# Two sorted-expert blocks cut into parts of four pairs, with GpSimd's row transfers held to two under way

## The edit

Both blocks are cut into parts (4, 4), which makes 80 units in each. Every scatter and every gather waits until the transfer two before it has landed: the transfers of a row's first and second slot signal on two semaphores. The pairs of a part are placed earlier and 6 units apart as before. The adding of epsilon moves from GpSimd to VectorE, and behind the units the order of the pairs' steps changes.

```diff
-    turn_of_pair = [(first_group[part_of_pair[i] + 1] + 1) * GROUP + 6 * (i - first_pair[part_of_pair[i]])
+    turn_of_pair = [first_group[part_of_pair[i] + 1] * GROUP + 12 + 6 * (i - first_pair[part_of_pair[i]])
...
-        sorted_in = [sem(f"sorted_in{p}") for p in PARTS]
+        sorted_in = [sem(f"sorted_in{k}") for k in range(2)]
...
-            sp.wait_ge(sorted_in[0], 16 * 2 * PT * parts[0])
+            sp.wait_ge(sorted_in[0], 16 * PT * first_pair[1])
+            sp.wait_ge(sorted_in[1], 16 * PT * first_pair[1])
...
                 for k in range(2):
+                    if t > 0:
+                        pool.wait_ge(sorted_in[k], 16 * t)
                     pool.indirect_dma_start(rows_dram[part][:, :], ..., core.normed[:, t, :], None)
-                            .then_inc(sorted_in[part], 16)
+                            .then_inc(sorted_in[k], 16)
...
+            def gather(i, rows):
+                for n in rows:
+                    k, t = n % 2, i * PT + n // 2
+                    if t > 0:
+                        pool.wait_ge(found_in[k], 16 * t)
+                    pool.indirect_dma_start(found[:, k, t, :], None, ...).then_inc(found_in[k], 16)
...
+                if i - 1 in after_units:
+                    gather(i, range(0, 2))
+                    if i - 2 in after_units:
+                        tail.of_x.power_shifted(pool, i - 2)
+                    gather(i, range(2, 6))
+                    tail.of_branch.power_shifted(pool, i - 1)
+                    gather(i, range(6, 8))
+                    continue
...
             for i in after_units:
                 stream(i)
+                moments(i)
+                fresh(i)
                 if i + 1 < PAIRS:
                     mix(i + 1)
-                moments(i)
-                fresh(i)
...
-            sorted_moe(core, "moe0", ..., (3, 3, 2), True, True)
+            sorted_moe(core, "moe0", ..., (4, 4), True, True)
...
-            sorted_moe(core, "moe2", ..., (1, 3, 2, 2), False, False)
+            sorted_moe(core, "moe2", ..., (4, 4), False, False)
```

More of the change, by code:

```diff
@@ L75, in __init__, with find_shifted, power_shifted @@
         self.rstd_ready = core.sem(f"{name}_rstd_ready")
+    def find_shifted(self, dve, row_of, shift):
+        for r in range(self.rows):
+            dve.bn_stats(self.parts[:, r, :], row_of(r))
+        dve.drain()
+        for r in range(self.rows):
+            dve.bn_aggr(self.moments[:, r, :], self.parts[:, r, :])
+        dve.drain()
+        dve.tensor_scalar(self.shifted[:], self.moments[:, :, 1], shift, None, ALU.add).then_inc(self.moments_ready, 1)
+        dve.drain()
+    def power_shifted(self, pool, turn):
+        pool.wait_ge(self.moments_ready, turn + 1)
+        pool.tensor_tensor(self.rstd[:], self.shifted[:], self.core.minus_half[:, 0:self.rows],
+                           ALU.pow).then_inc(self.rstd_ready, 1)
     def find_moments(self, dve, row_of):
@@ L612, in sorted_moe @@
         outs_stored = [sem(f"outs_stored{k}") for k in range(GROUP // 2)]
-        found_in = [sem(f"found_in{i}") for i in range(PAIRS)]
+        found_in = [sem(f"found_in{k}") for k in range(2)]
         rows_turned, rows_taken = sem("rows_turned"), sem("rows_taken")
@@ L685, in group @@
                     if final and j == 1 and more:
-                        sp.wait_ge(sorted_in[p + 1], 16 * 2 * PT * parts[p + 1])
+                        sp.wait_ge(sorted_in[0], 16 * PT * first_pair[p + 2])
+                        sp.wait_ge(sorted_in[1], 16 * PT * first_pair[p + 2])
                     if not final or j == 0 or more:
@@ L843, in scale_first @@
             def scale_first(i):
-                act.wait_ge(found_in[i], 16 * 2 * PT)
+                act.wait_ge(found_in[0], 16 * PT * (i + 1))
+                act.wait_ge(found_in[1], 16 * PT * (i + 1))
                 act.wait_ge(shares_ready, 1)
@@ L896, in _ @@
                 for k in range(2):
+                    if t > 0:
+                        pool.wait_ge(sorted_in[k], 16 * t)
                     pool.indirect_dma_start(rows_dram[part][:, :], bass.IndirectOffsetOnAxis(ap=slots[:, k, t:t + 1], axis=0),
[L898 to L905, removed]
+                                            core.normed[:, t, :], None).then_inc(sorted_in[k], 16)
+            def gather(i, rows):
[3 more added lines that the diff above has]
+                        pool.wait_ge(found_in[k], 16 * t)
+                    pool.indirect_dma_start(found[:, k, t, :], None, outs_dram[part_of_pair[i]][:, :],
+                                            bass.IndirectOffsetOnAxis(ap=slots[:, k, t:t + 1], axis=0)
+                                            ).then_inc(found_in[k], 16)
             for i in range(PAIRS):
@@ L910, in _ @@
                 if i > 0 and not beside:
-                    tail.of_branch.power(pool, i - 1)
-                    tail.of_x.power(pool, i - 1)
+                    tail.of_branch.power_shifted(pool, i - 1)
+                    tail.of_x.power_shifted(pool, i - 1)
                 if starts_part:
@@ L915, in _ @@
                         pool.wait_ge(outs_stored[j], 16 * first_group[part_of_pair[i] + 1])
-                gather(i, (0, 1))
+                if i - 1 in after_units:
[3 more added lines that the diff above has]
+                    gather(i, range(2, 6))
+                    tail.of_branch.power_shifted(pool, i - 1)
+                    gather(i, range(6, 8))
+                    continue
+                gather(i, range(0, 4))
                 if beside:
-                    tail.of_branch.power(pool, i - 1)
-                gather(i, (2, 3))
+                    tail.of_branch.power_shifted(pool, i - 1)
+                gather(i, range(4, 8))
                 if beside:
-                    tail.of_x.power(pool, i - 1)
-            tail.of_branch.power(pool, PAIRS - 1)
-            tail.of_x.power(pool, PAIRS - 1)
+                    tail.of_x.power_shifted(pool, i - 1)
+            tail.of_x.power_shifted(pool, PAIRS - 2)
+            tail.of_branch.power_shifted(pool, PAIRS - 1)
+            tail.of_x.power_shifted(pool, PAIRS - 1)
         @block.vector
@@ L1052, in mix @@
                     dve.drain()
-                tail.of_branch.find_moments(dve, bank_row(i))
+                tail.of_branch.find_shifted(dve, bank_row(i), EPS)
             def stream(i):
@@ L1063, in moments @@
                 dve.drain()
-                tail.of_x.find_moments(dve, bank_row(i))
+                tail.of_x.find_shifted(dve, bank_row(i), EPS)
             def fresh(i):
@@ L3881, in build @@
         if "moe0" in blocks:
-            sorted_moe(core, "moe0", Tail(core, "moe0", keep_rows=False, turned=True, bank=6), (3, 3, 2), True, True)
+            sorted_moe(core, "moe0", Tail(core, "moe0", keep_rows=False, turned=True, bank=6), (4, 4), True, True)
             core.end_of_block()
@@ L3895, in build @@
         if "moe2" in blocks:
-            sorted_moe(core, "moe2", Tail(core, "moe2", keep_rows=True, turned=False), (1, 3, 2, 2), False, False)
+            sorted_moe(core, "moe2", Tail(core, "moe2", keep_rows=True, turned=False), (4, 4), False, False)
             core.end_of_block()
@@ L3931, in records @@
         return np.concatenate(rows, axis=2).transpose(1, 0, 2)
-    for name, parts in (("moe0", (3, 3, 2)), ("moe2", (1, 3, 2, 2))):
+    for name, parts in (("moe0", (4, 4)), ("moe2", (4, 4))):
         step, goes_on = np.arange(GROUP * (max(parts) + 1)), np.ones(TILES)
```

## The program it belongs to

```python
h = gelu(x @ w1.T + b1); y = h @ w2.T + b2          # one expert, 128 -> 512 -> 128
routing = softmax(router(x))
weight, chosen = top_k(routing, 2)                   # two experts of eight for each row
branch = sum(weight[k] * expert[chosen[k]](x) for k in range(2))
# moe0 only: one more expert that every row goes through is added
x = x + layernorm(branch); next_input = layernorm(x)
```

## The kernel as it stood

| what | us |
|---|---|
| profiled execution, its own time / its span | 4652.95 / 4651.1 |
| moe0: first scatter / start of the last, the 64th | 919.96 / 1000.00 |
| moe0: first turn of sorted rows | 1042.12 |
| moe0: last unit's output added / last pair normalised | 1298.66 / 1354.51 |
| moe2: first scatter / start of the last | 3241.18 / 3321.01 |
| moe2: first turn of sorted rows | 3257.12 |
| moe2: fourth unit's GELU starts, after which units come evenly | 3330.96 |
| moe2: last unit's output added / last pair normalised | 3580.75 / 3623.79 |
| longest idle of ScalarE beside twelve gathers in a row: moe0 / moe2 | 8.93 / 9.60 |

### One profiled run, no edit

The page is one execution under the profiler, slowest core; times in us unless marked ns, Lnnn a source line. Parts: engine busy times, 40 slices in busy tenths (PEclk is TensorE's granted clock), DMA queues, the critical chain, the costliest instruction groups (busy, mean ns, idle before and its releaser), DMA issues. The chain is left out here.

```text
span 4651.1 us, 62916 instructions
## 1 busy us (share of the span) xinstructions
PE 3209.6 (69%) x17640; PEld 2272.1 (49%) x17641; DVE 2473.5 (53%) x6352; ACT 2079.1 (45%) x4707; POOL 1295.2 (28%) x1332
## 2 busy tenths in 40 slices
PE   3549975748637788868886888885485577610498
PEld 1116743438625556546563655554485455500376
DVE  5767855301346766567874444444023455589444
ACT  3446634215432888768884444441254333200132
POOL 1002211141321766466651000001413110165100
PEclk9779988768866999989998888986688666555599
DMA  1440021316510000000000000003464000000000
GB/s 31 74 74 5 5 59 42 95 48 185 155 43 20 1 1 0 1 20 1 0 1 17 1 0 0 0 0 98 116 182 132 7 0 0 2 0 0 20 0 18
DMA packets 156280, 169.01 MB, mean 36 GB/s; under 512 B 24473, under 2 KB 118891, under 8 KB 155723
## 3 DMA queue, kind: packets, MB, share of 16 engines
q1 hardware_dynamic: 141386, 143.92, 11.2%
q0 software_dynamic: 8192, 16.79, 1.2%
q10 hardware_dynamic: 6528, 6.29, 0.9%
HBM read 112.40 MB, written 43.02 MB: 33 GB/s over the span
## 5 line engine op out<-in xcount | busy, mean ns | idle before, releaser
L2523 POOL TENSOR_TENSOR local_size<-local_size,local_half_powers 128x8 f32<-128x8 f32 x128 | 257.3, 2010 | 199.2 <-DVE local_size L2589 195.2
L866 ACT ACTIVATE moe_hid<-bank,moe_record 128x128 f32<-128x128 f32 x736 | 210.6, 371 | 166.0 <-PE bank L774 88.3
L1078 DVE TENSOR_TENSOR moe_outs<-bank,moe_record 128x128 f32<-128x128 f32 x184 | 53.0, 291 | 430.1 <-PE bank L787 298.0
L90 POOL TENSOR_TENSOR branch_norm_shifted<-branch_norm_moments,eps 128x4 f32<-128x4 f32 x64 | 12.9, 201 | 923.6 <-DVE branch_norm_moments L83 923.4
L787 PE MATMUL bank<-moe_seconds,moe_hid 128*128 x1472 | 213.7, 292 | 68.3 <-ACT moe_hid L866 38.9
L2227 PE MATMUL bank<-local_wqkv,local_shifted 128*128 128x512 f32 x384 | 207.4, 632 | 58.0 <-DVEq L2581 25.0
L2032 DVE TENSOR_TENSOR ssm_mixer<-ssm_decay,bank 128x384 f32<-128x384 f32 x256 | 133.1, 552 | 201.2 <-PE bank L1694 177.5
L787 PEld LDWEIGHTS bank<-moe_seconds,moe_hid 128*128 128x128 f32 x1472 | 195.0, 206 | 73.4 <-issue 72.5
L774 PE MATMUL bank<-moe_rows_t,moe_record 128*128 128x128 f32 x1472 | 216.3, 295 | 0.0
L1844 ACT ACTIVATE ssm_decay<-bank 128x384 f32<-128x384 f32 x256 | 120.3, 490 | 192.0 <-PE bank L1667 134.0
L774 PEld LDWEIGHTS bank<-moe_rows_t,moe_record 128*128 128x128 f32 x1472 | 199.9, 211 | 0.3
(11 more groups left out here) (595 smaller groups left out, 9459.0 us busy)
## 6 DMA issues: line engine op xcount, KB each, us to landing
moe_record<-in_moe_records_dram SPq DMA_DIRECT2D x184, 322.0 KB
moe_sorted_rows<-moe_found SPq DMA_DIRECT2D x23, 512.0 KB, 6.5
moe_rows_in<-moe_sorted_rows SPq DMA_DIRECT2D x92, 128.0 KB
moe_sorted_outs<-moe_outs SPq DMA_DIRECT2D x92, 128.0 KB
rwkv_kept<-rwkv_keep SPq DMA_DIRECT2D x8, 768.0 KB, 11.7
rwkv_gate<-rwkv_kept SPq DMA_DIRECT2D x8, 512.0 KB, 3.5
moe_seconds<-in_moe_records_dram SPq DMA_DIRECT2D x16, 256.0 KB, 4.5
rwkv_values<-rwkv_sent_v ACTq DMA_DIRECT2D x16, 128.0 KB
```

The costliest lines, as they stand in the source:

```text
L866: last = act.activation(hid[:, k % 2, f, :], hbank[k % 2][:, f * UNIT:(f + 1) * UNIT], ACT.Gelu_apprx_tanh, bias=record[:, k, B1 + f:B1 + ...
L2523: pool.tensor_tensor(part, part, half_powers[:], ALU.pow).then_inc(scaled, 1)
```

## Forecast, written ahead of the run

Both blocks were taken as bound by runs of scatters, a transfer backlog before the instruction supply. Gains of 50, 20, 46 and 30 us less 51 lost made 95 us less: 4550 us, between 4480 and 4630.

## On the chip

Faster: a run takes 2.4% less time than it did.

The changed kernel takes 4529.51 us (median of four runs, 4522.49 to 4557.63), the kernel before 4646.88 us. The ratio is 0.9755, with a 95% interval of 0.971 to 0.9799: faster by 117 us. The prediction was 4550 us, between 4480 and 4630.

The account below looks back on a forecast made before the run.

Parts of the forecast that it names:

- That a limit of two would mostly remove the stalls: Both blocks: two transfers under way mostly remove the stalls, still allowing one transfer per 1.3 to 1.8 us.
- a backlog of transfers: Both blocks: row transfers pile up in front of the instruction supply and slow everything beside the scatters.
- 50 us at the start of moe0: Start of moe0: shared expert at 9.44 us a pair and 32 scatters end near 975, not 1042; 50 us gained.
- That moe2 starts later but evenly, worth 20 us: Start of moe2: waits for 32 scatters, about 58 us, then even units from about 3303 instead of 3325; 20 us gained.
- 24 fewer units, 46 us: Units of both blocks: 24 fewer at 1.9 us each, 46 us gained.
- Three fewer pairs among the units and no long runs of gathers, 30 us: Among the units: three fewer pairs and no long runs of gathers, together 30 us gained.
- Four pairs behind the units, 51 us lost: Block ends: four pairs instead of two, about 13 us each plus chain, some 75 us against 56 and 43; 51 lost.
- The named way to the other side: GpSimd's issuing itself stalls; waits only stretch scatters, starts gain nothing, about 4670 us; slower overall given 0.07.

## Looking back

### Why the prediction was nearly right, and by which wrong terms

The changed kernel took 4529.51 us, 117 us less than before, where 95 us less were forecast.

**The main cause, as the runs show it:** neither half of the change brings the gain by itself. With the new parts (4, 4), the new order of steps and no transfer waiting for another, the kernel gained 49 us; with the old parts and only the limit of two transfers under way it gained 32 us; both together gained 117 us, 36 more than the sum of the two. Most of it is in moe2, and the traces show why there. The stretch of moe2 from the first turned rows to the last unit's output took 323.6 us before, 236.7 with the parts alone, 306.8 with the limit alone and 192.7 with both. Without the limit, scatters follow each other every 1.26 us and ScalarE stood for 20.0 and 15.7 us beside them (up to 23.4 before). With the limit those stops go, but scatters beside units become slower (106 us for all 64 instead of 80), and under moe2's old parts the first pair's gathers, which GpSimd serves after all scatters, were asked for at unit 24, so that the units stood for some 40 us. The new parts ask for the first pair at unit 52, as the first part is longer and a part's first pair now comes 12 units behind the part's last one, where it was 8 (later, not earlier as the account of the change has it). The new order behind the units and the moved epsilon were not run apart from the parts.

**That a limit of two would mostly remove the stalls.** This step failed in moe0. The prediction took the stalls for a backlog of transfers and counted 50 us at the start of moe0; it was 19 (first scatter to first turn 122.2 us before, 103.0 after). The limit only makes GpSimd wait where transfers are slow. In moe0 it held GpSimd back in the first 29 us, while other loads came in (busy share of the transfer engines 0.34). From 938 to 1000 us the share was 0.21, and a scatter by itself takes 2.49 us from its start to the release of the next (seen with one scatter under way), so with two allowed GpSimd's own pace of 1.26 us is hardly held back. The Trainium skill's page "DMA: Bandwidth & Descriptors" (section "Anatomy of one DMA — SWDGE (gpsimd) path") gives a fixed 2.0 us and bytes / 436e3 us on top; for 64 KB that makes an estimate of 2.15 us, a little under the trace's 2.49. TensorE's stall came all the same, 46 us after the first scatter instead of 16. With the same limit on the old parts it came 27 us after, and that start gained 6 us only.

With one scatter under way the stall was gone and the shared expert done 55.5 us after the first scatter; with a fill and a drain on GpSimd after each scatter, and no wait on its landing signal, it was gone as well, with scatters 3.02 us apart. What holds is that unspaced scatters stall the other engines even with two at most under way; whether their pace or their number does it is open, as in both kernels without the stall mostly one was under way.

The same page of the Trainium skill (section "Queues, rings and completion order") says that a transfer engine serves its queues in turn, packet by packet; by that rule a long queue would not simply stand in front of another. The stall with a queue of two agrees with that. The prediction had the backlog stand in front of the supply of instructions; that is not borne out either. Of the queues that carry instructions the changed kernel's profile records, between 955 and 1000 us, this one packet (count, MB, share of the transfer engines):

```profile
q14 instruction: 1, 0.01, 0.1%
```

TensorE's timeline has 27 gaps in the same stretch, so these are not each a load of instructions through that queue. Which part of the chip TensorE waits for was not found out.

**That moe2 starts later but evenly, worth 20 us.** The sum held, by two errors that cancel, which is luck. The first 32 scatters took 42 us, not the 58 forecast, as GpSimd was held back only at its first few, and the first turn came at 46.9 us; then the units beside the other 32 scatters ran at about 2.7 us (20 outputs from 46.9 to 100 us after the first scatter) and not at the undisturbed 1.9. In undisturbed terms the units start at about 62 us (100 - 20 x 1.9) where they had started at about 84 (the fourth at 89.8): 22 us.

**24 fewer units, 46 us.** The count is fixed, 184 against 160, and undisturbed units still come every 1.90 us; the term stands.

**Three fewer pairs among the units and no long runs of gathers, 30 us.** This term was mis-sized most, and it is the step that failed by the largest amount. In moe0 the units' stretch exceeds 1.9 us a unit by 89 us before and by 49 us after; in moe2, from the point where the scatters no longer disturb, by 73 and by 25 us. That is 88 us saved where 30 were forecast; the forecast gave no price for a pair. The rows show about 18 us for each of moe0's five pairs before (89 / 5) and 12 for each of the four after (49 / 4), so the pairs that stay among the units became cheaper too. The limit on gathers is part of it: with the parts alone moe0's excess was 59 us, with both 49. What the later place of the pairs and the moved epsilon share in the rest was not run apart.

**Four pairs behind the units, 51 us lost.** The ends are 75.5 and 73.5 us long where 75 was forecast, against 55.9 and 43.0: 50 us lost. Before the change two pairs lay behind the units in moe2, as the forecast had it, but three in moe0. A pair now takes about 15 us there (two consecutive pairs reached ScalarE 14.95 us apart) and not 13, the rest of the chain correspondingly less.

The terms as measured are 19 + 22 + 46 + 88 - 50 = 125 us. They divide the 55 + 69 us that the two blocks gained within the profiled executions, so that they add up to it is no evidence of its own; the median of the runs moved by 117 us. The forecast terms were 50 + 20 + 46 + 30 - 51 = 95. The time came near because the start of moe0 was too high by 31 us and the pairs too low by 58: the two misses have opposite signs, and that is luck.

**The named way to the other side,** stalls from GpSimd's issuing and not from a backlog, so that the limit would cost time, fits moe0's start, where the stall stayed although at most two were under way, but its 4670 us did not come: moe0's start still gained 19 us, and in moe2 the loading of the units slowed the transfers and the limit turned that into pauses.

### What to carry to other kernels

A limit on transfers under way is a pause only where a transfer takes longer than the limit times the issue interval; here 2.49 us stood against two times 1.26, and the limit hardly held. Compare the two in the profile, and if the other engines stall beside unspaced indirect transfers, try spacing them out just enough. Spacing has its price behind it: whatever the same engine serves next (here the first pair's gathers, or the second part's rows) comes later, so where the first use of it stands must move too. Two halves of a change can be worth far more together than apart, 117 us against 49 and 32 here, when one half alone only moves the stop to another place.

### What the runs showed of the hardware

Beside indirect transfers of 64 KB that GpSimd starts every 1.26 us, engines that wait for none of them stand again and again. TensorE's single matmuls came with 1 to 3 us of "issue" ahead of each, which is idle time without a wait that the profile shows. It began 16 us after the first scatter (27 and 46 us in two kernels whose first scatters were partly spaced), and was over 4 to 7 us after the start of the last. At 2.49 us apart nothing of it was seen in the same stage. The transfer engines were far from full: from 919 to 1020 us in moe0 before the change, the share of the 16 was 0.23.

```profile
919.00:1020.00 101.00, 44.40 (x173) 28.30 (x171) 2.83 (x8) 12.26 (x19) 61.81 (x64) 0.65 0.23 73
```

This is the windows view of the kernel before, with the columns as above; the granted clock in that stretch was 0.65.
